# Cross attention: where the output projection's 32 row tiles stand among the steps of the stage

**Profiler page.** One profiled execution on the slowest core, in us unless ns is written; L12 is line 12 of the kernel. 1 busy time (PEld: TensorE's weight loads), 2 busy tenths in 40 slices (PEclk: granted clock), 3 DMA queues, 4 the chain that ended last, 5 costly groups with the idle time before them and its releaser, 6 DMA issues. The chain is left out here.

```text
span 3907.1 us, 77141 instructions
## 1 busy us (share of the span) xinstructions
PE 3115.2 (80%) x30736; PEld 1828.7 (47%) x30736; DVE 2732.7 (70%) x4021; ACT 2313.1 (59%) x4341; POOL 1073.2 (27%) x1851
## 2 busy tenths in 40 slices
PE   6999999778988732888848888988799879988733
PEld 3646464455665431444424454555445544555411
DVE  4748484666777655343438897788878887898678
ACT  3737375575676421322228887688767786788534
POOL 2232321143223133345522222222222221222122
PEclk9999999888988866999979999999999999999966
DMA  3030311255143287354469999999999999999843
GB/s 111 2 108 7 103 41 48 66 181 165 49 137 112 66 245 223 105 146 138 140 189 191 192 193 215 201 188 191 213 188 190 189 206 192 192 192 193 152 143 127
DMA packets 1359641, 579.45 MB, mean 148 GB/s; under 512 B 1213747, under 2 KB 1280819, under 8 KB 1356725
## 3 DMA queue, kind: packets, MB, share of 16 engines
q1 hardware_dynamic: 1355252, 557.74, 65.2%
q0 software_dynamic: 4032, 16.78, 1.3%
HBM read 171.73 MB, written 100.66 MB: 70 GB/s over the span
## 5 line engine op out<-in xcount | busy, mean ns | idle before, releaser
L2140 DVE SCALAR_TENSOR_TENSOR ca_halves<-ca_probs,ca_inv,ca_halves 128x1024 f16<-128x1024 f32 x512 | 655.7, 1281 | 153.3 <-ACT ca_halves L2077 147.4
L2077 ACT ACTIVATE ca_halves<-ca_probs,ca_inv 128x1024 f16<-128x1024 f32 x512 | 585.9, 1144 | 161.3 <-DMA ca_pt<-ca_halves 154.8
L2134 DVE TENSOR_REDUCE ca_neg_max<-banks 128x1 f32<-128x1024 f32 x512 | 624.3, 1219 | 67.8 <-PE banks L1959 67.2
L2069 ACT ACTIVATE ca_probs<-banks,ca_neg_max 128x1024 f32<-128x1024 f32 x512 | 568.0, 1109 | 96.9 <-DVE ca_neg_max L2134 93.1
L1959 PE MATMUL banks<-ca_kt,ca_qt 64*128 64x512 f16 x3072 | 383.6, 383 | 116.9 <-ACT ca_probs L2069 109.5
L1925 POOL TENSOR_SCALAR ca_inv<-ca_total 128x1 f32<-128x1 f32 x512 | 98.2, 192 | 1244.5 <-ACT ca_probs L2069 1244.5
L1979 PE MATMUL banks<-ca_pt,ca_v 128*64 128x256 f16 x6144 | 388.1, 276 | 3.2 <-DMA ca_pt<-ca_halves 2.8
L1979 PEld LDWEIGHTS banks<-ca_pt,ca_v 128*64 128x64 f16 x6144 | 319.3, 110 | 104.8 <-issue 87.4
L1928 POOL TENSOR_TENSOR ca_inv<-ca_inv,ca_minus_one 128x1 f32<-128x1 f32 x512 | 281.0, 549 | 42.6
L1959 PEld LDWEIGHTS banks<-ca_kt,ca_qt 64*128 64x128 f16 x3072 | 133.1, 95 | 307.2 <-issue 121.3
L1940 PE MATMUL banks<-ca_ct,ca_w 128*128 128x512 f16 x768 | 184.3, 392 | 73.0 <-DMA ca_ct<-ctx_part 54.5
(11 more groups left out here) (296 smaller groups left out, 5757.9 us busy)
## 6 DMA issues: line engine op xcount, KB each, us to landing
ca_w<-ca_w_parts SPq DMA_DIRECT2D x32, 768.0 KB, 5.5
wa_x<-in_x SPq DMA_DIRECT2D x32, 256.0 KB, 5.2
wa_ring<-in_x SPq DMA_DIRECT2D x32, 256.0 KB, 3.4
x_after_window_attention<-wa_ring SPq DMA_DIRECT2D x32, 256.0 KB, 2.6
ba_tokens<-wa_tok_turned SPq DMA_DIRECT2D x32, 256.0 KB, 2.8
ba_xt<-ba_tokens SPq DMA_DIRECT2D x32, 256.0 KB, 3.4
ba_ring<-x_after_window_attention SPq DMA_DIRECT2D x32, 256.0 KB, 3.3
ctx_part<-ba_kt SPq DMA_DIRECT2D x8, 1024.0 KB, 6.2
```

The costliest lines, as they stand in the source:

```text
L2069: act.activation(probs[:, slot, :], scores(i), ACT.Exp, bias=neg_max[:, slot:slot + 1], accum_out=total[:, slot:slot + 1]).then_inc(exped, 1)
L2077: act.activation(halves[:, slot, 0, :], probs[:, slot, :], ACT.Copy, scale=inv[:, slot:slot + 1]).then_inc(split_hi, 1)
L2134: dve.tensor_reduce(out=neg_max[:, slot:slot + 1], in_=scores(i), axis=X_AXIS, op=ALU.max, negate=True).then_inc(maxed, 1)
L2140: dve.scalar_tensor_tensor(out=halves[:, slot, 1, :], in0=probs[:, slot, :], scalar=inv[:, slot:slot + 1], in1=halves[:, slot, 0, :], op0= ...
```

**Starting point.**

- median of 3 runs: 3915.12 us (3907.78 to 3916.45)
- profiled execution: 3908.85 us
- its span, first to last instruction: 3907.1 us
- cross attention, first matmul to last addition: about 2017.7 to 3722.9 us
- matmul busy, VectorE, ScalarE over the span: 80%, 70%, 59%

**Reference program.**

```python
def _L1_xattn_ref(q, k, v, wq, wk, wv, wo):      # q = layernorm(x); k = v = ctx_1024
    MODEL_DIM, N_HEADS, HEAD_DIM = 512, 16, 64
    qh = (q @ wq.T).reshape(B, Sq, N_HEADS, HEAD_DIM).transpose(0, 2, 1, 3)
    kh = (k @ wk.T).reshape(B, Sk, N_HEADS, HEAD_DIM).transpose(0, 2, 1, 3)
    vh = (v @ wv.T).reshape(B, Sk, N_HEADS, HEAD_DIM).transpose(0, 2, 1, 3)
    scores = jnp.einsum('bhqd,bhkd->bhqk', qh, kh) / jnp.sqrt(jnp.float32(HEAD_DIM))
    attn = jax.nn.softmax(scores, axis=-1)
    ctx = jnp.einsum('bhqk,bhkd->bhqd', attn, vh)
    ctx = ctx.transpose(0, 2, 1, 3).reshape(B, Sq, N_HEADS * HEAD_DIM)
    return ctx @ wo.T
...
x = x + _L1_xattn_ref(_layernorm(x, axis=-1), ctx_1024, ctx_1024, ...)
```

**Modification.** The ring `ot` grows from 8 pairs to 11 (`OT_SLOTS`). So the results of a batch stay while the next batch's first three pairs are made, and its tiles move to steps 2, 5, 10, 13, 18, 21, 26, 29 of the next batch, the steps that the default places of the items leave empty. The special rows of `AT` for turns 1 to 3 go; turn 0's items start two steps later, at 2. `out_high` waits for the tiles that used a slot last. For the last batch each tile is cut in two: `partly_at` makes the product of the first six pairs (18 matmuls) at steps 246 to 253 and VectorE adds it to the residual (`partly_added`); the tile itself then has the last two pairs (6 matmuls), and VectorE adds that too, a second addition for these 8 tiles. Stores and reloads follow their tiles as before.

```diff
+OT_SLOTS = PAIRS + 3
+EARLY_PAIRS = PAIRS - 2
...
-        ot = [sb(f"ca_ot{p}", [P, PAIRS, S], F16) for p in range(2)]
+        ot = [sb(f"ca_ot{p}", [P, OT_SLOTS, S], F16) for p in range(2)]
...
+        AT = {0: (2, 3, 4, 6, 5, 7), PAIRS - 1: (0, 1, 2, 3, 4, 5)}
...
+            return BATCH * (b + 1) + ((2, 5, 10, 13, 18, 21, 26, 29)[t] if b + 1 < B else t - 2)
...
+        partly_at = {STEPS - 10 + t: t for t in range(NT)}
...
+                    begun = sum(1 for at in partly_at if at < step)
+                    if begun:
+                        pe.wait_ge(partly_added, begun)
...
+                def out_product(b, t, pairs):
+                    terms = [(pair, p, q) for pair in pairs for p, q in TERMS]
+                    for pair, p, q in terms:
+                        last = pe.matmul(psum[:, SPARE, :], ot[p][:, (PAIRS * b + pair) % OT_SLOTS, t * P:(t + 1) * P],
+                                         wo[q][:, pair, :], start=((pair, p, q) == terms[0]),
+                                         stop=((pair, p, q) == terms[-1]))
+                    return last
...
+                        out_product(b, t, range(PAIRS) if b + 1 < B else range(EARLY_PAIRS, PAIRS)).then_inc(out_projected, 1)
+                    if step in partly_at:
+                        spare_free(step)
+                        pe.wait_ge(wo_loaded, 32)
+                        pe.wait_ge(ot_lo, GROUPS * (B - 1) + 4 * EARLY_PAIRS)
+                        out_product(B - 1, partly_at[step], range(EARLY_PAIRS)).then_inc(partly_projected, 1)
...
-                    if g >= GROUPS and g % GROUPS < 4:
+                    last_use = g // 4 - OT_SLOTS
+                    if last_use >= 0:
...
+                        act.wait_ge(out_projected, NT * (last_use // PAIRS) + 2 * (g % 4) + 2)
...
+                        if b + 1 == B:
+                            dve.wait_ge(partly_added, t + 1)
...
+                    if step in partly_at:
+                        t = partly_at[step]
+                        rows = n.residual_rows(dve, B - 1, t)
+                        dve.wait_ge(partly_projected, t + 1)
+                        dve.scalar_tensor_tensor(out=rows, in0=psum[:, SPARE, :], scalar=1 / WS, in1=rows,
+                                                 op0=ALU.mult, op1=ALU.add).then_inc(partly_added, 1)
```

More of the change, by code:

```diff
@@ L1810, in cross_attention @@
         out_projected = sem("ca_out_projected")
+        partly_projected, partly_added = sem("ca_partly_projected"), sem("ca_partly_added")
         qscale = 1.0 / (WS * DX ** 0.5)
@@ L1818, in cross_attention @@
         OUT_BANK, SPARE = 6, 7
-        AT = {0: (0, 1, 3, 5, 2, 4), 1: (2, 3, 5, 7, 10, 11), 2: (4, 5, 6, 7, 8, 9), 3: (2, 3, 4, 5, 6, 7),
-              PAIRS - 1: (0, 1, 2, 3, 4, 5)}
+        AT = {0: (2, 3, 4, 6, 5, 7), PAIRS - 1: (0, 1, 2, 3, 4, 5)}
         def item_step(turn, i):
@@ L1830, in tile_step @@
         def tile_step(b, t):
-            return BATCH * (b + 1) + ((-2, -1, 0, 1, 4, 6, 8, 9) if b + 1 < B else (-2, -1, 0, 1, 2, 3, 4, 5))[t]
+            return BATCH * (b + 1) + ((2, 5, 10, 13, 18, 21, 26, 29)[t] if b + 1 < B else t - 2)
         qk_at = {item_step(turn, i): (turn, i) for turn in range(1, TURNS) for i in range(QK)}
@@ L1859, in out_parts @@
         def out_parts(g):
-            pair, at = divmod(g % GROUPS, 4)
-            return [ot[p][:, pair, at * 2 * P:(at + 1) * 2 * P] for p in range(2)]
+            turn, at = divmod(g, 4)
+            return [ot[p][:, turn % OT_SLOTS, at * 2 * P:(at + 1) * 2 * P] for p in range(2)]
         with nc.Block() as block:
@@ L2081, in out_high @@
                     act.wait_ge(weighted, g + 1)
-                    if g >= GROUPS and g % GROUPS < 4:
-                        act.wait_ge(out_projected, NT * (g // GROUPS - 1) + 2 * (g % GROUPS) + 2)
+                    last_use = g // 4 - OT_SLOTS
+                    if last_use >= 0:
+                        act.wait_ge(out_projected, NT * (last_use // PAIRS) + 2 * (g % 4) + 2)
                     act.activation(out_parts(g)[0], psum[:, OUT_BANK, 0:2 * P], ACT.Copy,
```

**Outcome.** The edit saved 1.1% of the run time.

| | before | after |
|---|---|---|
| median | 3913.79 us (3907.78 to 3916.45) | 3869.31 us (3865.55 to 3879.56) |
| span of the profiled execution | 3907.1 us | 3870.8 us |
| ratio of the times | | 0.9893, 95% interval 0.9869 to 0.9916 |

The change is 44 us faster by the medians and 36.3 by the spans. The windows account for the 36.3 of two single executions; what the medians show beyond that is not assigned to any part. The time lies in the forecast's range and between the likeliest case (3880) and the rival that hides more (3850).

The account below looks back on a forecast made before the run. Ordinary turns were taken as bound by the loop over transposes, turns round batch ends by TensorE. Gains of 7 + 12 + 16 = 35 us took the profiled 3908.9 to 3874, forecast as a median of 3880, range 3852 to 3904.

Parts of the forecast that it names:

- the likeliest case: Whole kernel: the forecast itself, 3880 us as median, given a chance of 0.52.
- What bounds: Cross-attention stage: ordinary turns of 48.2 us are paced by the loop through transposes; TensorE bounds turns after a batch's end.
- Tile turns: First four turns after each batch end: 50.9 us of steps plus 1.5 lost each, gaining 7 us in all.
- The second turn's 6.8: Second turn after a batch's end, before the change: 6.8 us lost, blamed on weights queued behind a store and reload.
- the slower rival: Tile turns: weights, store and reload close together lose 6.8 us in each of twelve; 3945 us, chance 0.08.
- The last turn: Each batch's last turn: one tile and one item fewer gain 4.1 us an end, 12 in all; ends 0 and 16.
- TensorE bounds again: Second half of a batch's last turn: a step falls from 8.12 to 5.53 us, and the missing item gives 1.5.
- The early parts: Last batch, steps 246 to 253: 18 added matmuls make each step 6.80 us, 11.6 us lost in all.
- The end: From score 255 to the last addition: 56.1 us becomes 26.9 plus 1.5 for slow running, 27.7 us gained.
- The ring's wait: ScalarE's copies in `out_high`: waiting for tiles to free ring slots costs nothing, with a cover of 25 us.
- the order does not get through: Rival: additional waits at bank 7 and the ring hold the tiles, gains and losses cancel; 3911 us, chance 0.05.
- Interleaving hides more: Rival: idle TensorE in ordinary turns hides tiles; 24 us in tile turns, 24 in last turns, 17 at end; 3850, chance 0.15.

**Why the prediction was right, point by point.**

**What bounds.** Right. Tile steps and item steps kept 8.12, 5.53 and 8.62 us in their new places, and ordinary turns stayed bound by the loop over transposes (47.5 us, matmuls busy 40.1).

**Tile turns: 50.9 and a loss of 1.5.** The arithmetic held; the loss was mis-sized. 619.0/12 = 51.6 leaves 0.7, just below the low end of 0.8. So 16 us were gained instead of 7. The loss had been taken half way between two turns of the kernel before, of which the first had five tiles; the putting back of store, reload and weights in one row shows that even with them a tile turn loses only 1.3.

**The second turn's 6.8.** The step that failed: the whole loss was put down to the weights behind store and reload, with "What else it costs comes in the same chain a step later". The weights were 3.0. Of the other 3.8, the trace without them puts 3.35 at an item placed too close to its reader. This did not enter the sum, but it set the far bound of the range's reasoning and the price of the slower rival.

**The last turn: 4.1 an end.** Mechanism right in one half, wrong in the other. That the context wait is not on the path: shown by bringing it back. That "TensorE bounds again" in the second half, worth a tile and an item: it does not; the turn was set by loads among transposes (14.9 us of it), and the missing work only made TensorE stand still longer. 1.4 an end, 4 us instead of 12, and the turn took 61.3 us where 58 to 59 had been named as the sign. The lower end of 0 was the nearer one.

In "TensorE: Matmul & The Clock Gate", section "Loop structure matters more than you think", the Trainium skill says that matmuls behind a long wait for DMA run cold. The trace agrees in so far as a score behind 6.46 us of idle time takes 2.74 us instead of 1.47, at a granted clock of 0.50. The 5 us that the prediction worked out for the three waits' removal did not appear: the wait moved and the matmuls behind it stayed cold.

**The early parts: 11.6 lost.** Measured 11.9, 6.83 us a step for 6.80. The eight extra additions are hidden.

**The end: 28.4 from score 255.** Measured 28.8. The idle time ahead of the last groups came, 3.28 us, with 2.72 for the tile and 3.17 for the weighing behind it instead of 1.47 and 2.81: 1.6 us, for which 1.5 had been set. The way was not quite the one forecast. The last half group was to start when its transpose lands, 4.6 us behind the last low part; that would be 3669.8 + 4.6 = 3674.4, and it starts at 3676.10, without idle time behind a tile that had itself stood 0.99 us. Neither wait carries a name in the profile. For the 3.28 us, VectorE's addition for the tile before ends 0.2 us ahead of their end (3665.61 + 0.68), behind its work on the scores, so bank 7, which a side job waits for, is the likely cause. By this reading the tiles' turn at bank 7, not the landing, held the last group; no run tried it. Net 15.4 for 16.1, and 15.9 with the early parts alone.

**The ring's wait** in `out_high` cost nothing: ScalarE's copies of the results (line 2102) stood idle for the weighing alone, 119.2 us over the stage where it was 121.5 before. With it "the order does not get through" is out.

**The sum.** 7 + 12 + 16 = 35 against 16.3 + 4.2 + 15.4 = 35.9 in the same places. Two terms erred by 8 to 9 us each, in opposite directions; that the sum agrees is partly luck. "Interleaving hides more" had claimed 24, 24 and 17: it came near for the tile turns, with two thirds of its gain, and was wrong for the last turn. "Perfetto Trace Analysis" of the Trainium skill, section "Optimization Strategy", says that interleaving regimes may help. These runs do not settle it: the tile turns gained 16 us, but by the sum above those were losses that went, while the step lengths of the four turns rose by 1.5 us an end.

**What to carry to other kernels.**

Step lengths read once from a stretch where an engine is full can be added up for the same work in another order; the unknown is what is lost between them, and it is worth asking of each earlier loss whether a read placed too close to its write explains it before a queue is blamed. When moved work gains more than its step lengths explain, the old places had losses of their own, and mending those alone is the experiment to run. Where DMA sets a stretch, work taken off TensorE comes back as idle time, so ask what the engine that it waits for is waiting for. A long wait whose removal only uncovers the next one costs nothing, however large it is in the profile.

**What was not expected of the hardware.**

- A store, a reload and 768 KB of weights directly ahead of the transposes cost 0.8 us a turn on the mean, though the transposes behind them take longer (10.52 us for three, against 8.15 for three in the turn before, and 22 us more of ScalarE's waiting over the stage).
- Loads of context and tokens beside transposes cost 14.9 us at each batch end, and placing half of them elsewhere gained 2 at best.
- The stage's start lay between 2034.7 and 2044.6 us in the twelve profiled executions (both kernels and the ten experiments), with the same instructions ahead of it. Spans of single executions differ by up to 10 us for reasons outside the stage. The windows inside it repeat better: the twelve tile turns took 619.0 and 618.9 us in the change's two profiles, and 615.3 to 620.1 in the five experiments that left them as they are. The three last turns took 188.1, 190.6 and 185.8 us in the three profiles with the tiles in their old places and 183.9, 184.0 and 181.9 in those of the new, so there is a gain there, but 4.2 us is not its exact size.
